# One phase: 21 expert tiles run between the steps of the last group, 18 follow; tokens are ranked group by group

## The chip, the cores and the metric

One core of a Trainium2 chip runs one program. TensorE (PE) multiplies and transposes, VectorE (DVE), ScalarE (ACT) and GpSimd (POOL) work elementwise and on reductions, and each takes its instructions in order. SyncE (SP) issues transfers, POOL issues indirect ones, and ACT can issue plain ones. The metric is the device time of one execution in microseconds (us). Lower is better.

## What is computed

A decoder layer on 32 sequences of 128 tokens, model width 256: a state-space block, cross attention with 8 heads, and a mixture of experts in which each token goes to one of 8 experts beside a shared one. Cut to what matters:

```python
# state space: 512 channels x 16 states, along the 128 tokens of a sequence
h = exp(dt_t * A) * h + dt_t * x_t * B_t;  y_t = sum(h * C_t)
y = (y + x_conv * D) * silu(z);  x = x + y @ W_out
# cross attention: q from layernorm(x), k and v from a context of width 512
x = x + concat(tgt, softmax(q k^T) v) @ W_xo + b_xo
# experts: hn = layernorm(x); e = argmax(hn @ gate_w); score = sigmoid(max logit)
x = x + swiglu(hn; shared) + score * swiglu(hn; expert e)
```

## The kernel before

**Phase A** (`run_groups`) takes the 32 sequences in 8 groups of 4, 512 tokens each. A group's scan is 64 units (16 states x 4 channel chunks). For a unit POOL multiplies (`u`, line 988), ACT makes the decay (line 721), DVE scans (line 887), PE transposes the result (line 559) and DVE accumulates it seven units later (line 894). Between the units of one group each engine runs steps of the neighbouring groups: convolution of the next one, attention and experts' input of the one before. What stands where is set by tables (`PE_SLOT`, `ACT_SLOT`, `DVE_SLOT`, `POOL_SLOT`, `SP_SLOT`): a step is issued at unit 64 x window + slot, and steps wait for each other by semaphores. A step is named as in the tables: `k`, `v`, `q` are projections, `s` scores, `nm` scaling of the softmax, `a` its transposes, `av` weighted values, `o` and `xo` output projections into the residual `x1`, `ln2`, `ln3` norms, `t2`, `t3` transposes of the normed tokens, `g`, `u`, `dn` the shared expert, `lg` the routing logits with their argmax, `xs` the normed tokens times their score, `bx` the bias b_xo added by POOL (line 939). The last group has no neighbour behind it. Its steps after the scan, called the tail here, run alone on the engines.

SP stores `xs` (line 374) and `out` (line 379), reloads the residual for the next group (line 350), stores the one-hot choice of each token (line 371), and after the last accumulation, behind the residual's load in its queue, reads the 12 MB of expert weights into the memory that the scan used (line 389).

**Phase B** (`route_and_run_experts`) starts when all engines have met at the end of phase A. It reads the one-hot table back, counts and ranks all 4096 tokens on DVE (lines 1125 to 1174) and PE (lines 1105 to 1109, 32 products that scatter token numbers into 39 tiles of 128 slots), and then runs 39 tiles, each of one expert: POOL gathers 128 rows of `xs` (line 1071), PE transposes them (1206), multiplies by gate (1223) and up (1230) weights, transposes the activation (1214), multiplies by the down weights (1240), and POOL adds the rows into `out` (1192). Rings of three hold the gathered rows and the results. PE's order for tile j is: transpose rows of j+1, gate j, transpose activation j-1, up j, down j-1.

## Time and profile before

| | us |
|---|---|
| median of 3 runs (lowest to highest) | 1596.04 (1595.49 to 1596.58) |
| the profiled execution | 1592.76 |
| its span, first to last instruction | 1591.0 |
| busy in the span: PE, DVE, ACT, POOL | 1332.6, 1204.3, 910.7, 1071.1 |
| granted clock of PE, mean, as a share of full speed | 0.894 |

The profile gives, for one execution, the busy time of every engine, what ended each idle stretch, and a timeline. Times inside the span are counted from its start. A share of busy time over the whole span mixes stretches with different limits, so the rows below are by stretch.

### The profile page before, as it was taken

Reading aid. Unit: us, or ns where it says so; the run is one execution under the profiler, and the core shown is the slowest. Engines: PE = TensorE matmul, PEld = TensorE weight load, DVE = VectorE, ACT = ScalarE, POOL = GpSimd, SP = SyncE. Lnnn points to the kernel's source line nnn. Section 1 sums busy time; section 2 is a strip of 40 time slices with the busy share of each in tenths; the row PEclk is TensorE's granted clock in tenths of the full one; section 3 lists DMA queues with packets and bytes.
Section 4 is the critical chain, followed back from the end, with each engine's and each line's share of the span. In section 5 each row is a group of like instructions: output and inputs, shape, how many; then the busy total and the mean of one; then the engine's idle time right before and its main releaser. Section 6 shows DMA issues by size and latency. Waiting matters only on the chain. (4 is left out here: it accounts for less than half of the span.)

```text
span 1591.0 us, 23448 instructions
## 1 busy us (share of the span) xinstructions
PE 1332.6 (84%) x6718; PEld 890.2 (56%) x6718; DVE 1204.3 (76%) x1720; ACT 910.7 (57%) x2120; POOL 1071.1 (67%) x915
## 2 busy tenths in 40 slices
PE   5568888997998799789969988996796647999996
PEld 2334655674566557556746755674573435556553
DVE  3899999999999999999999999999951151223221
ACT  3765589569857965886697579456604301222221
POOL 0999898889898887979888898886611001443432
PEclk8577798998999799899979998998997676999998
DMA  6103102021211122121112201121127010222222
GB/s 184 49 34 80 48 29 72 30 73 33 81 49 46 36 72 68 34 81 39 63 34 68 74 28 56 33 81 33 41 92 266 1 31 20 40 44 44 41 45 27
DMA packets 66348, 91.43 MB, mean 57 GB/s; under 512 B 10256, under 2 KB 37904, under 8 KB 66224
## 3 DMA queue, kind: packets, MB, share of 16 engines
q1 hardware_dynamic: 58736, 79.70, 16.1%
q0 software_dynamic: 7488, 10.23, 4.0%
q8 instruction: 59, 0.97, 0.3%
q14 instruction: 65, 0.53, 0.1%
HBM read 75.75 MB, written 14.16 MB: 57 GB/s over the span
## 5 line engine op out<-in xcount | busy, mean ns | idle before, releaser
L988 POOL TENSOR_TENSOR shared<-shared 128x512 f32<-128x512 f32 x512 | 641.1, 1275 | 58.9 <-DVE shared L887 52.3
L887 DVE TENSOR_TENSOR_SCAN shared<-bank,shared 128x512 f32<-128x512 f32 x512 | 622.1, 1215 | 14.9 <-ACT bank L721 9.5
L721 ACT ACTIVATE bank<-shared,a_neg 128x508 f32<-128x508 f32 x512 | 359.4, 705 | 155.3 <-DVE shared L887 155.0
L559 PE MATMUL bank<-ident,shared 128*128 128x128 f32 x2048 | 339.4, 301 | 96.0 <-DVE acc L894 84.9
L559 PEld LDWEIGHTS bank<-ident,shared 128*128 128x128 f32 x2048 | 267.9, 155 | 234.4 <-DVE shared L887 122.0
L894 DVE SCALAR_TENSOR_TENSOR acc<-bank,c_tok,acc 128x512 f32<-128x512 f32 x480 | 351.3, 732 | 19.3 <-PE bank L559 18.0
L1192 POOL DMA_INDIRECT out<-e_y,slot x39 | 61.9, 1586 | 139.8 <-DVE e_y L1305 136.9
L632 ACT ACTIVATE sc<-bank,s_nmax 128x128 f32<-128x128 f32 x256 | 92.6, 390 | 36.9 <-DVE s_nmax L832 36.9
L1267 ACT ACTIVATE e_xT<-e_bank 128x256 f32<-128x256 f32 x39 | 15.0, 384 | 165.2 <-PE e_bank L1206 165.2
L1295 DVE SCALAR_TENSOR_TENSOR e_act<-e_th,e_bank 128x512 f32<-128x512 f32 x39 | 26.8, 688 | 106.9 <-ACT e_th L1278 106.9
L962 POOL TENSOR_TENSOR shared<-shared 128x508 f32<-128x508 f32 (+2 forms) x84 | 96.0, 1143 | 3.0
L404 PE MATMUL bank<-ident,sc 128*128 128x128 f32 x256 | 50.3, 331 | 55.5 <-ACT sc L641 52.0
L641 ACT ACTIVATE sc<-sc,s_rec 128x128 f32<-128x128 f32 x256 | 89.5, 444 | 0.0
L910 POOL TENSOR_SCALAR s_rs<-s_mv 128x4 f32<-128x4 f32 x16 | 3.7, 231 | 121.3 <-DVE s_mv L747 121.3
L1223 PE MATMUL e_bank<-shared,e_xT 128*128 x156 | 77.6, 621 | 4.7 <-issue 3.0
L399 PE MATMUL bank<-shared,w_in 128*128 128x512 f32 x128 | 75.3, 705 | 5.8 <-ACT sc L632 5.1
L399 PE MATMUL bank<-xn1T,w_in 128*128 128x512 f32 x128 | 75.0, 702 | 5.1 <-ACT sc L632 5.1
L1240 PE MATMUL e_bank<-shared,e_actT 128*128 x312 | 73.8, 379 | 0.8 <-ACT e_actT L1284 0.8
L1230 PE MATMUL e_bank<-shared,e_xT 128*128 x156 | 74.0, 597 | 0.0
L1240 PEld LDWEIGHTS e_bank<-shared,e_actT 128*128 128x128 f32 x312 | 59.2, 190 | 25.2 <-issue 19.2
L404 PEld LDWEIGHTS bank<-ident,sc 128*128 128x128 f32 x256 | 35.4, 170 | 66.5 <-issue 61.8
L1071 POOL DMA_INDIRECT e_x<-xs,slot x39 | 38.7, 992 | 46.4 <-DVE slot L1174 31.7
(183 smaller groups left out, 2329.9 us busy)
## 6 DMA issues: line engine op xcount, KB each, us to landing
shared<-b_rows SPq DMA_DIRECT2D x128, 256.0 KB, 3.2
ctx_at<-in_ctxT SPq DMA_DIRECT2D x8, 1024.0 KB, 6.9
shared<-in_x SPq DMA_DIRECT2D x8, 512.0 KB, 3.8
x<-in_x SPq DMA_DIRECT2D x8, 512.0 KB, 3.9
xs<-xn SPq DMA_DIRECT2D x8, 512.0 KB, 3.2
out<-x SPq DMA_DIRECT2D x8, 512.0 KB, 3.0
shared<-in_rt_gate SPq DMA_DIRECT2D x1, 4096.0 KB, 16.3
shared<-in_rt_up SPq DMA_DIRECT2D x1, 4096.0 KB, 26.2
```

The lines of the kernel that those rows point to most:

```text
L399: return nc.tensor.matmul(out, lhsT, rhs, start=first, stop=last)
L404: ins = nc.tensor.transpose(out[:, b * P:(b + 1) * P], src(b), m.ident[:])
L559: ins = nc.tensor.transpose(m.hT[i % HT_BANKS][:, c * P:(c + 1) * P], m.h[:, n % H_RING, c, b * P:(b + 1) * P], m.ident[:])
L632: ins = nc.scalar.activation(m.sc[:, k % ATT_RING, b * P:(b + 1) * P], bank("s", k, g)[:, b * P:(b + 1) * P], ACT.Exp, bias=m.small["nmax" ...
L641: ins = nc.scalar.activation(sc, sc, ACT.Copy, scale=m.small["rec"][:, k * GB + b:k * GB + b + 1])
L721: nc.scalar.activation(m.dA[i % DA_RING].rearrange("p (b t) -> p b t", b=GB)[:, :, 1:P], m.dt[g % 2][:, c, :].rearrange("p (b t) -> p b t" ...
L887: nc.vector.tensor_tensor_scan(m.h[:, n % H_RING, c, :], m.dA[i % DA_RING], m.u[:, i % U_RING, :], 0.0, ALU.mult, ALU.add).then_inc(S["h_r ...
L894: stt(m.acc[:, b, :], m.hT[i % HT_BANKS][:], m.c_tok[g % 2][:, b, n:n + 1], m.acc[:, b, :], ALU.mult, ALU.add).then_inc(S["acc_done"], 1)
L962: tt(cv[:, :, j:P], cv[:, :, j:P], tap[:, :, 0:P - j], ALU.add).then_inc(S["conv_done"], 1)
L988: tt(m.u[:, i % U_RING, :], m.dtx[g % 2][:, c, :], m.bb[:, n % B_RING, :], ALU.mult).then_inc(S["u_ready"], 1)
L1223: ins = nc.tensor.matmul(g_bank[j % 2][:], xT[:, j % 2, k, :], w_gate[:, bass.ds(e * (KD * FF) + k * FF, FF)], start=(k == 0), stop=(k == ...
L1240: ins = nc.tensor.matmul(y_bank[:, 0:D], actT[:, j % 2, k, :], w_down[:, bass.ds(e * (KF * D) + k * D, D)], start=(k == 0), stop=(k == KF ...
```

## The change

Phase B is gone as a phase: its tiles are issued by the same four engines inside `run_groups`.

- **Ranking by group.** After `lg` of a group PE computes, in a new step `rk`, each token's place in its expert's region of a list in HBM (`order`), and DVE turns it into row numbers; POOL writes the token numbers there by four indirect transfers (`sc`, 4 bytes for each of 128 rows). The store of the one-hot table and its reading back are removed.
- **Two sets of tiles.** Seven groups hold 3584 tokens, thus at least 21 full tiles; DVE's `tiles_of(0)` finds them, POOL reads their lists, PE turns the lists (`turn`), and 21 tiles (`EARLY`) run. The 18 that are left take the last group's tokens too; their table is made while tile 14 is on DVE, their numbers at tile 18.
- **In between.** Four tables (`PE_EXPERTS` and so on) say how many pieces of expert work stand ahead of a named step of the last group. On PE all pieces up to the transposes of tile 11 stand before the last group's last `dn`; the rest follows.
- **Memory.** The tiles use the buffers of the scan, and one bank each for gate, up and down products; the transposes of rows and of activations share one. Before, gate, up and activation transposes had two each.
- **Hand-over.** The stores of group 6 and the last residual's load move from SP to ACT, so the weights no longer stand behind them.
- **Bias.** `bx` on POOL is removed; PE adds b_xo in `xo` by one more product of one row.
- **All five slot tables** are new.

```diff
+EARLY = EARLY_GROUPS * GT // P - (E - 1)
+TURN = EARLY - 3
-PE_SLOT = {("z0", 0): -25, ("z", 0): -24, ("z0", 1): -13, ("z", 1): -12, ("y", 0): 0, ("y", 1): 0, ("y", 2): 0,
+PE_SLOT = {("z0", 0): -27, ("z", 0): -26, ("z0", 1): -13, ("z", 1): -12, ("y", 0): 0, ("y", 1): 0, ("y", 2): 1,
...
+PE_EXPERTS = {("t2", 0, 7): 1, ("q", 0, 7): 2, ("q", 1, 7): 3, ("s0", 0, 7): 4, ("s", 0, 7): 6,
...
+                elif name == "rk":
+                    pe.wait_ge(S["onehot"], g + 1)
...
+                    mm(blocks, row, m.region[0:1, :, :], True, False)
+                    mm(blocks, m.before[:], m.oh[:, GB:2 * GB + 1, :], False, False)
+                    for b in range(1, GB + 1):
+                        mm(blocks, m.plus_one.broadcast_to([P, P]), m.oh[:, GB - b:2 * GB + 1 - b, :], False, False)
+                    ins = mm(blocks, row, m.base[0:1, :].unsqueeze(1).broadcast_to([1, GB + 1, E]), False, True)
...
+                    ins = mm(o, m.plus_one[32:33, :].broadcast_to([1, P]), m.b_xo, False, True)
...
+                elif part == 1 and j < TILES:
+                    pe.wait_ge(S["xT_read"], j + 1)
+                    if j == 0:
+                        pe.wait_ge(S["h_ready"], UNITS)
+                        pe.wait_ge(S["last_loaded"], 16 * len(last_loads))
+                    else:
+                        pe.wait_ge(S["g_read"], j)
...
+            def hand_over(name, k, g):
+
+                if (name, k, g) == STORES_AT:
+                    act.wait_ge(S["xs_ready"], GROUPS - 1)
+                    nc.scalar.dma_start(a["xs"][bass.ts(GROUPS - 2, GT)].rearrange("(b p) c -> p b c", p=P), m.xn[:]
+                                        ).then_inc(S["xs_stored"], 16)
...
+                if (name, k, g) == RESIDUAL_AT:
+                    act.wait_ge(S["base_stored"], 16 * (GROUPS - 1))
+                    nc.scalar.dma_start(m.x1[:], a["x"][bass.ts(GROUPS - 1, GT)].rearrange("(b p) c -> p b c", p=P)
+                                        ).then_inc(S["x_res"], 16)
...
-                elif name == "bx":
-                    pool.wait_ge(S["ln2_ready"], GB * (g + 1))
-                    tt(m.x1[:], m.x1[:], m.b_xo[:].unsqueeze(1).broadcast_to([P, GB, D]), ALU.add).then_inc(S["bias_added"], 1)
+                elif name == "sc":
+                    if part == 0:
+                        wait_count(pool, "scattered", 16 * GB * g)
...
+                    nc.gpsimd.indirect_dma_start(a["order"], bass.IndirectOffsetOnAxis(ap=m.place[:, part:part + 1], axis=0),
+                                                 m.token[:, part:part + 1], None).then_inc(S["scattered"], 16)
```

How it moves instructions, at three places. First ACT, at the end of the last group's scan. `s_top` is the tanh of group 6's largest logit, `th_z` and `kv_act` are the gate and the keys of the last group. Before:

```order
L677 ACTIVATE sc<-bank 128x512 [waits s_bank_free0,s_bank_full]
L672 ACTIVATE s_top<-s_mx 128x4 [waits s_top_logit]
L590 ACTIVATE th_z<-bank 128x512 [waits s_y_gated,s_bank_full] x2
L594 ACTIVATE kv_act<-bank,b_src 128x512 [waits s_bank_full]
L668 ACTIVATE xn<-x,s_nb,s_rs 128x256 [waits s_xs_stored,s_rs2]
```

and now:

```order
L851 ACTIVATE sc<-bank 128x512 [waits s_bank_free2,s_bank_full]
L764 ACTIVATE th_z<-bank 128x512 [waits s_y_gated,s_bank_full] x2
L768 ACTIVATE kv_act<-bank,b_src 128x512 [waits s_bank_full]
L846 ACTIVATE s_top<-s_mx 128x4 [waits s_top_logit]
L920 DMA xs<-xn 128x4x256 [waits s_xs_ready]
L924 DMA out<-x 128x4x256 [waits s_bank_free2,s_bank_free3]
L928 DMA x<-in_x 128x4x256 [waits s_base_stored]
L842 ACTIVATE xn<-x,s_nb,s_rs 128x256 [waits s_xs_stored,s_rs2]
```

The tanh moved behind the keys, and the three transfers came in ahead of the norm `xn`.

Second POOL, at the same place: `s_score` and `xn` are the step `xs` of group 6, `order` the list, `th_c` the buffer of the tiles' lists, `s_rs` the start of `ln2` of the last group. It now reads:

```order
L1297 TENSOR_SCALAR s_score<-s_top 128x4 [waits s_top_tanh]
L1301 TENSOR_TENSOR xn<-xn,s_score 128x1024 [waits s_bank_full,s_ln3_ready,s_score]
L1308 IOTA token 128x4 [waits s_scattered]
L1311 DMA order<-token,place 34688x1 [waits s_place_ready,s_tokens]
L1311 DMA order<-token,place 34688x1 x3
L1345 IOTA w_dt 128x1 [waits s_bank_full]
L1346 IOTA w_dt 128x32
L1323 DMA th_c<-order,w_dt 21x128 [waits s_scattered,s_rows]
L1239 TENSOR_SCALAR s_rs<-s_mv 128x4 [waits s_ln2_ready,s_mv2_ready]
```

Before, `s_score`, `xn` and three more gating products stood there and nothing between them and `s_rs`; the four writes, two `IOTA` and the reading of the list came in between.

Third PE, in the tail, from the keys to the first transposes of the softmax. Before (`mask_neg` and `kv_act,q_up` are the scores, `sc` the softmax):

```order
L404 MATMUL bank<-ident,xn 128x128 x3
L399 MATMUL bank<-xnT,w_tgt 128x512 [waits s_bank_free0,s_bank_free2,s_bank_free1]
L399 MATMUL bank<-xnT,w_tgt 128x512 [waits s_bank_free0,s_bank_free2] x3
L399 MATMUL bank<-mask_neg,constants 128x512 [waits s_bank_free1,s_bank_free2,s_mask_neg,s_bank_free0,s_bank_free3]
L399 MATMUL bank<-mask_neg,constants 128x512 x3
L399 MATMUL bank<-kv_act,q_up 128x128 x8
L399 MATMUL bank<-kv_act,q_up 128x128 [waits s_bank_free1]
L399 MATMUL bank<-kv_act,q_up 128x128 x7
L404 MATMUL bank<-ident,sc 128x128 [waits s_normed,s_bank_free3]
```

and now, of the stretch behind the second half of the scores (`ident,acc` transposes rows of a tile, `shared,acc` is a gate or up product, `ident,w_in` the transposes of an activation):

```order
L490 MATMUL bank<-kv_act,q_up 128x128 x7
L712 MATMUL bank<-ident,acc 128x128 [waits s_xT_read,s_x2]
L712 MATMUL bank<-ident,acc 128x128
L675 TENSOR_LOAD w_dt [waits s_g_read,s_xT_read]
L675 ISA x2
L702 ISA
L702 MATMUL bank<-shared,acc 128x512
L702 ISA
L702 MATMUL bank<-shared,acc 128x512
L684 MATMUL bank<-ident,w_in 128x128 [waits s_u_read,s_xT_read]
L684 MATMUL bank<-ident,w_in 128x128 x3
```

An up product and then the first `ident,sc` follow: a tile's pieces stand where the two neighbours stood side by side.

## Rows read from the trace of the kernel before

**Rows 1.** Windows of the span: length, busy (instructions), mean granted clock, DMA share.

```profile
core 0: us, PE busy (x) PEld busy (x) DVE busy (x) ACT busy (x) POOL busy (x), PEclk, DMA share, GB/s
1151.40:1202.70 51.30, 50.52 (x220) 35.04 (x218) 21.79 (x46) 8.42 (x17) 13.51 (x13) 1.00 0.40 143
1202.70:1291.00 88.30, 57.70 (x304) 37.95 (x304) 20.62 (x48) 32.30 (x118) 3.78 (x6) 0.71 0.25 85
1291.00:1333.90 42.90, 16.34 (x70) 15.19 (x70) 15.13 (x36) 0.00 (x0) 4.37 (x9) 0.52 0.09 25
1333.90:1578.80 244.90, 236.46 (x858) 141.81 (x856) 69.78 (x116) 57.42 (x117) 95.84 (x74) 0.99 0.25 40
...
392.00:538.00 146.00, 130.13 (x759) 89.84 (x760) 139.99 (x194) 109.55 (x260) 125.80 (x108) 0.94 0.19 55
```

**Rows 2.** Waits of DVE, 43 to 1152 us: total us, times, longest.

```profile
DVE acc L894 <- PE bank L559: 12.5, 24, 2.8
DVE shared L887 <- ACT bank L721: 9.5, 25, 1.2
...
DVE shared L887 <- POOL shared L988: 4.3, 4, 1.6
```

**Rows 3.** Groups by line, 392 to 538 us: busy us, mean ns, idle before.

```profile
L852 DVE TENSOR_REDUCE s_m<-s_eq 128x4 f32<-128x32 f32 x1 | 0.2, 186 | 0.0
...
L939 POOL TENSOR_TENSOR x<-x,b_xo 128x1024 f32<-128x1024 f32 x1 | 2.4, 2376 | 0.0
```

**Rows 4.** Single lines over the span: duration ns min/median/max, first and last start.

```profile
L988 POOL TENSOR_TENSOR shared<-shared x512: 1255/1273/1315, 41.9 to 1146.1; 128x512 f32<-128x512 f32 x171
...
L1192 POOL DMA_INDIRECT out<-e_y,slot x39: 1552/1587/1641, 1348.3 to 1580.8; - x39
...
L1071 POOL DMA_INDIRECT e_x<-xs,slot x39: 946/988/1242, 1327.3 to 1559.3; - x39
```

**Rows 5.** Timeline around the last hand-over, by engine: start, length, instructions, [idle before].

```profile
1169.08 0.20 ACT L672 ACTIVATE s_top<-s_mx 128x4 f32<-128x4 f32 x1 [5.05 <-DVE s_mx L846]
...
1183.73 0.69 ACT L594 ACTIVATE kv_act<-bank,b_src 128x512 f32<-128x512 f32 x1 [5.25 <-PE bank L399]
...
1174.67 1.89 POOL L975 TENSOR_TENSOR xn<-xn,s_score 128x1024 f32<-128x1024 f32 x1
...
1181.06 0.39 SPq L379 DMA_DIRECT2D out<-x  x1
1184.03 0.37 SPq L350 DMA_DIRECT2D x<-in_x  x1
1184.50 0.92 SPq L389 DMA_DIRECT2D shared<-in_rt_gate  x1
...
1188.03 0.69 DVE L816 TENSOR_TENSOR x<-x,bank 128x512 f32<-128x512 f32 x1 [7.04 <-DMA x<-in_x]
1190.63 0.69 DVE L816 TENSOR_TENSOR x<-x,bank 128x512 f32<-128x512 f32 x1 [1.92 <-PE bank L399]
...
1197.40 0.63 PE L404 MATMUL bank<-ident,xn 128*128 128x128 f32 x4
```

**Rows 6.** Issues of transfers by line: count, KB each, median us to landing.

```profile
shared<-in_rt_down SPq DMA_DIRECT2D x1, 4096.0 KB, 33.2
...
e_x<-xs,slot POOLq DMA_INDIRECT x39, 2.8
```

**Rows 7.** Timeline of PE before and in the tail.

```profile
1190.43 7.07 PE L399 MATMUL bank<-w_src,ctx_at 128*128 128x256 f32 x32
...
1215.10 1.09 PE L404 MATMUL bank<-ident,sc 128*128 128x128 f32 x4 [5.62 <-ACT sc L641]
...
1263.11 1.94 PE L404 MATMUL bank<-ident,xn 128*128 128x128 f32 x8 [6.79 <-ACT xn L668]
```

**Rows 8.** The chain that ended last: start, length, line; gate products of two tiles.

```profile
1429.36 1.96 PE e_bank L1223 x4
...
1550.79 1.98 PE e_bank L1223 x4
```

More of the change, by code:

```diff
@@ L135, in program @@
             if 0 <= group < GROUPS:
-                at = first.get((name, k), window * SLOTS + slot) if group == 0 else window * SLOTS + slot
+                at = moved.get((name, k, group), window * SLOTS + slot)
                 steps.setdefault(at, []).append((name, k, group))
@@ L330, in run_groups, with experts, up_to @@
     k_ap, v_ap = m.kv_act[:, 0:2, :], m.kv_act[:, 2:4, :].rearrange("p a (b f) -> p (a b) f", f=D)
+    w_gate, w_up, w_down = expert_weights(m.shared)
+    def experts(table, step):
+        issued = [0]
+        def up_to(count):
+            while issued[0] < count:
+                step(issued[0])
+                issued[0] += 1
+        return lambda name, k, g: up_to(table.get((name, k, g), 0)), up_to
     with nc.Block() as block:
@@ new lines, in product, with expert_x @@
+            def product(out, lhsT, chunks, w, e, width):
+                for k in range(chunks):
+                    ins = nc.tensor.matmul(out, lhsT[:, k, :], w[:, bass.ds(e * (chunks * width) + k * width, width)],
+                                           start=(k == 0), stop=(k == chunks - 1))
+                return ins
+            def expert_x(j):
+                pe.wait_ge(S[f"x{j % X_RING}"], 16 * (j // X_RING + 1))
+                wait_count(pe, "aT_read", j - 2)
+                wait_count(pe, "xT_read", j)
+                for k in range(KD):
+                    ins = nc.tensor.transpose(m.xT[:, k * P:(k + 1) * P], m.e_x[:, j % X_RING, k * P:(k + 1) * P], m.ident[:])
+                ins.then_inc(S["xT_full"], 1)
@@ L873, in _ @@
+            ahead_of, up_to = experts(DVE_EXPERTS, expert)
             first_stats()
```

619 lines of the change are left out of this document (326 added, 293 removed), and 99 rows, old and new, of tables (ACT_EXPERTS, ACT_SLOT, DVE_SLOT, PE_EXPERTS).

## The prediction, made before the changed kernel ran

> **What bounds the kernel now.** I read the windows of the span first, since they say what is busy where [rows 1]. In one group of the scan phase (392 to 538 us, 146 us) DVE is busy for 140.0, PE for 130.1, POOL for 125.8, ACT for 109.6: DVE bounds the first 1151 us. The scans run from 43.2 to 1151.4. DVE's waits there come to some 43 us in all, most of them short; the largest is for PE's transposes, 12.5 us in 24 waits, then ACT's decay, 9.5 us [rows 2]. From 1151.4 to 1202.7 PE is busy for 50.5 of 51.3 us, with the last group's projections. Then come three stretches in which no engine is full: the tail (88.3 us, PE busy for 57.7 at a mean granted clock of 0.71), the phase change with the routing (42.9 us, PE busy for 16.3 at 0.52), and the 39 tiles (244.9 us, PE busy for 236.5 at 0.99). The last product ends at 1578.8, 12.2 us before the end of the span (1591.0). So 388.3 us lie behind 1202.7, and in 65.6 of them, up to the last product, PE is idle (30.6, 26.6 and 8.4 in the three stretches); the slow clock costs it more on top.
>
> A tile costs PE 6.07 us: gate products of two tiles that lie 20 apart in the chain start at 1429.36 and 1550.79 [rows 8], and 121.43 / 20 = 6.07.
>
> **The change part by part.**
>
> *Scan phase, groups 0 to 6.* DVE gets four small operations of `rk` per group; a small reduction over the same 128x32 took 0.19 us [rows 3], so 4 x 0.19 = 0.8 us, and six groups' worth lie inside the scan: 5 us on the bounding engine, if none of it falls into a wait. PE gets the small products of `rk` and eight of 256 columns for the bias; 32 such products took 7.07 us [rows 7], so 8 x 0.22 = 1.7, and `rk` about 1.5: +3.2 on 130.1, below DVE's 140. POOL loses the bias, 2.4 us [rows 3], and gets four indirect writes per group. The trace has no write of 4 bytes for each of 128 rows; the nearest rows are POOL's gather at 0.99 us and its adding write at 1.59 us an instruction [rows 4]. So 4.0 to 6.4 us, less 2.4, plus small operations: +2 to +4.5 on 125.8. POOL stays below DVE on average, but a write is an interruption in a queue that feeds the scan every 1.8 us. All five tables are new, and what they do to the 43 us of DVE's waits can go both ways. I take +8 us over the phase (5 of DVE's work, 3 of more waits); bounds -4 (a tenth of the waits goes, the operations fall into others) and +25 (6 groups x 4 us, the whole of POOL's growth landing on the scan).
>
> *The last hand-over.* Today `s_top` of group 6 stands early on ACT (1169.08), POOL has `xn` scaled by 1176.56, SP stores it, stores `out` at 1181.06, and issues the residual at 1184.03 and the weights at 1184.50, so that the residual lands at 1188.03 while hardly any weight has moved; `o` 0 and 1 run at 1188.03 and 1190.63 and the transposes `t2` at 1197.40, 6.8 us behind `o` 1 [rows 5]. In the change the tanh stands behind the keys on ACT. Their copy ran at 1183.73 and ends at 1184.4 [rows 5]. So: tanh to 1184.8, POOL's product (1.89 us) to 1187, the store of `xs` at 1187 and of `out` next; the residual is issued once `out` has landed, and takes its own time to land. The weights no longer stand behind these. They wait only for the last accumulation, and start about 1170; their last part takes 33.2 us to land [rows 6], so until about 1204 all three transfers share the queues with 12 MB. The residual's 4 us from the store's issue to `o` 0 today (3.0 from `out` to the residual's issue, 4.0 to its landing) become, at between one and two times these, 7 to 14 behind 1187.7: `o` 0 at 1195 to 1202. A second wait stands beside it: DVE's table of tiles (`tiles_of`, some 20 small operations that each wait for the one before, about 5 us) is ahead of `o` 0 and needs a number list that POOL makes behind `xn` and the four writes, 1187 + 4 x 1.0 to 1.6 = 1191 to 1194, thus 1196 to 1199. I take `o` 0 at about 1200 and `t2` 6.8 + 0.7 us later, 1207, instead of 1197.4: 10 us, and as PE has little to put there it idles and may be given the slower clock for a moment, +2. **+12 us at the start of the tail**; bounds +6 (`o` 0 at 1195: POOL's writes are cheap and the residual isn't slowed) and +18.
>
> The Trainium skill bears on this ("DMA: Bandwidth & Descriptors", section "Queues, rings and completion order"): a DMA engine takes packets from its queues in turn, so a transfer on ACT's queue is not held behind the weights on SP's, but gets a share. By that page the stores take some two times as long and the residual lands at the late end above, near 1202. No row of before shows two such queues at once.
>
> *The weights* for the experts land at about 1204 instead of 1218, before the first tile needs them (at about 1210): nothing.
>
> *From the first `q` to the last product: PE's work.* At full clock the tail's PE work is, by rows at full speed (0.22 us for 256 columns, twice that for 512): `q` 3.4, scores 4.1, softmax transposes 3.8, `av` 1.9, `xo` 6.9, `t3` 0.9, shared gate and up 32 x 0.43 = 13.8, `lg` 1.7, `dn` 6.9: 43.4. The window checks it: 57.7 us at clock 0.71 is 41.0 if all of it scales, 57.7 if none does [rows 1]. Bias 1.7 and `rk` 1.5 make it 46.6. Tiles: 38 x 6.07 + 9.6 for the first and the last (what does not overlap with a neighbour) = 240.3. Together 286.9, if PE never waits and keeps the full clock.
>
> What is idle: *(a)* at the tail's junctions. Today PE waits 5.62 us ahead of the first softmax transposes and 6.79 ahead of `t3` [rows 7], and what it waits for there is chains over DVE and ACT. Now pieces of tiles of 0.5 to 1.8 us stand in these places, but ACT and DVE do the tiles' steps too, in between the softmax's, so the chains get longer. Counted through for each wait I get 9 us; bounds 3 and 40 (the latter if the tiles' operations on ACT and DVE stand in the way as often as they help; PE was idle 30.6 of 88.3). *(b)* the second table: the last group's `sc`, its list read back, `turn`, behind tile 18, and the gathers that wait for these rows. It stands among full tiles: gathers take 2.8 us to land, at most 4.3 [rows 6], and three tiles' rows are ahead. Three late landings of about 1.2 us are in the 20 x 6.07 neighbours today; I take 9 for all of it, bounds 3 and 20. So 286.9 + 18 = **305 us**, bounds 293 and 345.
>
> *From the last product to the end*: 12.2 us as today.
>
> *What is gone*: the phase change and the routing, 42.9 us; the tail's idle time and slow clock, 88.3 - 43.4 = 45 us, of which 18 + 3 come back as above.
>
> **Sum.** 1202.7 + 8 + 12 + 305 + 12.2 = 1540 for the span. The profiled execution took 1.8 us more than its span (1592.76 against 1591.0): **1542 us**, 51 below the profiled run and 54 below the median 1596.04, which itself lies 3.3 above the profiled run; the runs shown spread by 1 us, so the forecast could sit up to 3 higher by that alone. In pieces, the gain is 388.3 - 317.2 = 71 behind 1202.7, less 20 ahead of it.
>
> **Rivals.**
>
> *Cheaper hand-over and scan.* DVE's new work falls into its 43 us of waits, POOL's writes cost nothing on the path, `o` 0 comes at 1195: scan 0 and hand-over +6, thus 1542 - 8 - 6 = 1528; with the low ends of (a) and (b) 1516. For it: 43 us of waits are there to take 5 us of work, and POOL idles for 20 us a group. Against it: the waits are short and many, few are long enough to take four linked operations.
>
> *The scan phase pays for the ranking.* POOL's new transfers stand between `u` products, and every group pays 3 to 4 us: 6 x 4 = 24 in place of 8, thus 1558. For it: POOL is at 86% of the group already, and DVE waited for it 4.3 us in four waits of up to 1.6 [rows 2]. Against it: rings of several buffers lie between them.
>
> *Merging does not fill.* In the tail PE waits now for an attention step, now for a tile's, since each engine takes both in a fixed order: 40 us of idle time in place of 18, thus 1564 to 1567. For it: chains of the softmax go ACT, DVE, ACT, and a late tile piece on ACT delays the next step of the softmax. Against it: both engines are less than half busy there (20.6 and 32.3 of 88.3 us [rows 1]), and 10 tiles add 10 x 1.8 = 18 us to DVE and 15 to ACT, by their busy time in the 39 tiles [rows 1].
>
> *Slower than before.* POOL's indirect writes are slowed by DVE, which is busy 96% of the time in the scan: POOL's queue would take 125.8 - 2.4 + 4T for a group, T being the time of one write. It becomes the bound at T = 5.6 us (146 us a group), and all that the change gains is gone when six groups pay 8.9 us each, at T = 7.9 us, five times the 1.59 of the adding write [rows 4]; at T = 8 the time is 1598. Against it: POOL's own products beside a busy DVE are all between 1255 and 1315 ns [rows 4], and the known writes and gathers ran beside a DVE that was busy for 69.8 of 244.9 us [rows 1]. For it: no indirect transfer ran beside the scan, so no row shows T there. The Trainium skill ("SBUF — State Buffer", section "SBUF: two separate sides") says that DVE and GpSimd share a port as an exclusive lock, and that the descriptors of a transfer issued by GpSimd cannot be written while DVE runs an operation that takes both ports; it gives about 3.1 us in place of 0.62, the same factor of five. By that page T would go towards 8 only if the scan and the accumulation were of that kind; they read one operand from a PSUM bank or stand uniformly beside POOL, and on it alone I would not move the sum.
>
> That the change does not do what it says (the tiles in the tail wait for the weights or the lists, so that they run behind the tail as before): the lists are complete at 1194, the first rows land near 1209; tiles would be late by 5 us, not by 50. I leave it inside the third rival.
>
> **How the numbers follow.** Forecast 0.50 (1530 to 1552), cheaper 0.20 (1515 to 1530), scan pays 0.13 (1552 to 1562), merging does not fill 0.10 (1558 to 1575), slower 0.05 (above 1596), other 0.02. The range takes all the forecast, most of the cheaper case and the scan's, and half of the merging's: 1516 to 1568, which leaves out about 0.15. A measurement of this kernel can tell about 0.2% from no change; 3 us around the old time hold 0.01, above lies 0.06, below 0.93.
>
> **What would show it.** Scan: the last scan `shared` of DVE at 1151 + 8; POOL's write rows (below 2 us or above 5); DVE's waits for POOL. Hand-over: `o` 0 at 1200 and `t2` at 1207, with PE idle for 8 us ahead of it. Tail: PE's idle time between `q` 0 and the last `dn` (9 us or 40) and the granted clock (near 1.0 in place of 0.71). Tiles: gates 6.07 us apart behind the tail, a gap at tile 18. End: 12 us behind the last product. The prediction fails if the scan phase moves by more than 25 us, if single banks of gate and up make a tile's cycle longer than 6.07 (0.3 us on it are 12 us in all), or if the tail's chains over ACT and DVE set its length.

## The result and the profile after

| | us |
|---|---|
| changed kernel, median of 4 runs (lowest to highest) | 1573.4 (1571.37 to 1574.4) |
| kernel before beside it, median of 4 runs | 1595.76 (1594.1 to 1596.58) |
| ratio, with its 95% interval | 0.9863 (0.9847 to 0.9878) |
| span of the profiled execution | 1572.7 |
| forecast | 1542 (1516 to 1568) |

The kernel is faster by 1.4%, where 3.4% was forecast, and the time lies 5 us above the range. The trace after says where the 31 us are. The windows of the changed kernel, in the same columns as [rows 1]; one period of a group, the last hand-over in two parts, then all from the last group's first `q` to the last product, and the end:

```profile
591.10:737.90 146.80, 130.53 (x747) 88.39 (x746) 138.68 (x196) 107.86 (x255) 125.77 (x110) 0.98 0.19 53
...
1174.10:1222.50 48.40, 48.40 (x216) 34.24 (x214) 23.33 (x60) 4.09 (x8) 15.48 (x15) 1.00 0.64 180
1222.50:1252.00 29.50, 6.54 (x19) 3.92 (x19) 3.42 (x13) 4.13 (x8) 5.72 (x8) 0.60 0.73 200
...
1252.00:1559.60 307.60, 288.62 (x1187) 175.49 (x1185) 93.69 (x184) 89.53 (x235) 104.91 (x86) 0.98 0.22 36
...
1559.60:1572.70 13.10, 0.00 (x0) 0.00 (x0) 0.42 (x1) 0.00 (x0) 1.54 (x1) 0.66 0.14 18
```

In a table beside the forecast (the last scan starts at 1174.1, `q` at 1252.0, the last product ends at 1559.6):

| stretch | before | forecast | after | off by |
|---|---|---|---|---|
| up to the last scan | 1151.4 | 1159.4 | 1174.1 | +14.7 |
| last scan to the first `q` | 51.3 | 63.3 | 77.9 | +14.6 |
| `q` to the last product | 376.1 | 305 | 307.6 | +2.6 |
| last product to the end | 12.2 | 12.2 | 13.1 | +0.9 |

The merged part took the length that was worked out: PE busy for 288.6 us (286.9 forecast), idle for 19.0 (18), at a granted clock of 0.98. All but 3.5 us of the miss is ahead of it, in equal halves.

**The scan phase.** Per group of 64 scans, from one group's first scan to the next's, it took 143.3 us before and takes 146.8 now, in each of the five groups in the middle. Waits of DVE, as in [rows 2], from 43 to 1174 us of the changed kernel:

```profile
DVE x L1036 <- PE bank L490: 16.5, 11, 2.2
DVE acc L1221 <- PE bank L731: 13.2, 19, 1.2
DVE shared L1214 <- ACT bank L938: 7.1, 21, 0.6
DVE s_nmax L1052 <- PE bank L490: 6.9, 13, 1.7
DVE shared L1214 <- POOL shared L1379: 6.4, 4, 3.4
DVE x L1034 <- PE bank L490: 5.4, 6, 0.9
```

DVE waits longer for PE's products for the residual: 16.5 us at L1036, `o` and `xo` together, where the kernel before had 5.9 us (`DVE x L816` in its waits). POOL is not it: its writes of the list took it 0.96 to 1.24 us each, at the low end of the bounds, and DVE waited 6.4 us in all for its products. How PE spends a group shows in windows of it, the kernel before first (from the shared gate products to the next group's keys and values; the stretch of the softmax; the rest up to the next gate products):

```profile
727.00:783.00 56.00, 55.77 (x278) 40.75 (x277) 54.23 (x80) 30.99 (x61) 47.20 (x44) 1.00 0.19 57
783.00:837.00 54.00, 40.70 (x272) 27.18 (x271) 51.94 (x68) 49.44 (x140) 48.62 (x40) 0.84 0.11 36
837.00:868.00 31.00, 29.26 (x166) 18.95 (x165) 29.09 (x43) 24.84 (x53) 25.07 (x22) 1.00 0.27 86
```

and the changed kernel:

```profile
740.00:803.00 63.00, 63.00 (x318) 45.97 (x317) 59.94 (x89) 37.04 (x72) 55.89 (x50) 1.00 0.20 53
803.00:855.00 52.00, 37.49 (x265) 23.43 (x263) 49.76 (x67) 48.65 (x145) 44.76 (x39) 0.93 0.12 39
855.00:885.00 30.00, 28.26 (x159) 18.02 (x160) 27.19 (x39) 20.87 (x39) 23.27 (x22) 1.00 0.25 80
```

The mean of a group (PE busy for 128 of 143.3 us) hides that for some 85 of them, from `xo` through the shared expert to the next keys and values, PE has no gap, and idles only around the softmax. I read one average where the trace had two stretches with different limits. (My window of 146 us was also longer than the period: in one period of 143.3 us DVE was busy for 137.5 us, POOL for 123.2.)

**The hand-over.** ACT's queue and PE after the last scan:

```profile
1206.62 0.69 ACT L768 ACTIVATE kv_act<-bank,b_src 128x512 f32<-128x512 f32 x1 [2.84 <-PE bank L490]
1207.20 0.20 ACT L846 ACTIVATE s_top<-s_mx 128x4 f32<-128x4 f32 x1
1209.69 0.38 ACTq L920 DMA_DIRECT2D xs<-xn  x1
1210.17 0.53 ACTq L924 DMA_DIRECT2D out<-x  x1
1230.08 0.39 ACTq L928 DMA_DIRECT2D x<-in_x  x1
...
1238.35 1.29 DVE L1036 TENSOR_TENSOR x<-x,bank 128x512 f32<-128x512 f32 x2 [18.59 <-DMA x<-in_x]
...
1245.76 1.94 PE L495 MATMUL bank<-ident,xn 128*128 128x128 f32 x8 [3.80 <-ACT xn L842]
```

and the issues of transfers, in the columns of [rows 6]:

```profile
shared<-in_rt_down SPq DMA_DIRECT2D x1, 4096.0 KB, 45.8
...
out<-x ACTq DMA_DIRECT2D x1, 512.0 KB, 19.9
x<-in_x ACTq DMA_DIRECT2D x1, 512.0 KB, 8.2
```

Apart from the shift of the whole phase by 22.7 us, the order of events is the forecast's: tanh behind the keys, store at 1210.2 (1187.7 + 22.7 = 1210.4), the table of tiles complete at 1219.8. The 12 MB of weights landed at 1242.9 (1197.1 + 45.8) and their first product ran at 1255.9, so that they cost nothing at that place. But the store of `out` took 19.9 us and the residual 8.2 where the kernel before had 3.0 and 4.0 [rows 5]: 28 us where I had 7 to 14.

### The profile page after: what moved, and what is told of

It reads as the page before. It is cut to its first block, busy times and chain, and to the rows that moved or that the text cites. A ratio compares the mean times of both kernels' runs of the same rounds, so it can differ in the third digit from the quotient of the medians.

```text
span 1572.7 us, 23788 instructions
## 1 busy us (share of the span) xinstructions
PE 1338.0 (85%) x6830; PEld 881.2 (56%) x6830; DVE 1204.9 (77%) x1759; ACT 915.1 (58%) x2120; POOL 1092.5 (69%) x949
## 3 DMA queue, kind: packets, MB, share of 16 engines
q1 hardware_dynamic: 55136, 77.87, 16.5%
## 4 chain that ended last, share of the span: by engine, by line
PE 54%; ACT 15%; issue 7%; DMA 6%; DVE 5%; POOL 2%; ACTq 0%; POOLq 0%; DVEq 0%
PE bank L490 35%; PE bank L731 8%; PE bank L702 6%; ACT sc L806 5%; DMA out<-acc,w_dt 4%; ACT bank L938 3%; ACT sc L815 3%; PE bank L495 3%; DMA out<-x 1%; DVE shared L1214 1%; DVE acc L1221 1%; ACT ctx_at L742 1%; DVE s_nmax L1052 1%; DVE s_st L964 1%; POOL shared L1379 1%
## 5 line engine op out<-in xcount | busy, mean ns | idle before, releaser
L1367 POOL DMA_INDIRECT out<-acc,w_dt x39 | 61.9, 1588 | 170.1 <-DVE acc L1197 141.1
L702 PE MATMUL bank<-shared,acc 128*128 x312 | 151.4, 608 | 4.1 <-issue 4.0
L1186 DVE SCALAR_TENSOR_TENSOR w_in<-w_in,bank 128x512 f32<-128x512 f32 x39 | 26.8, 688 | 90.9 <-ACT w_in L902 90.7
L742 ACT ACTIVATE acc<-bank 128x256 f32<-128x256 f32 x39 | 14.9, 383 | 123.2 <-PE bank L712 123.2
L702 PEld LDWEIGHTS bank<-shared,acc 128*128 128x128 f32 x312 | 54.3, 193 | 48.7 <-issue 48.1
L702 PE MATMUL bank<-shared,xn1T 128*128 x312 | 75.8, 386 | 5.2 <-ACT xn1T L742 5.2
L702 PEld LDWEIGHTS bank<-shared,xn1T 128*128 128x128 f32 x312 | 59.6, 193 | 28.9 <-issue 22.5
L902 ACT ACTIVATE w_in<-bank 128x512 f32<-128x512 f32 x39 | 23.4, 599 | 67.2 <-PE bank L702 67.2
L490 PE MATMUL bank<-xnT,sh_up 128*128 128x512 f32 x128 | 61.8, 593 | 0.0
L490 PE MATMUL bank<-xnT,sh_gate 128*128 128x512 f32 x128 | 60.1, 597 | 2.0 <-ACT xnT L742 2.0
## 6 DMA issues: line engine op xcount, KB each, us to landing
shared<-in_rt_down SPq DMA_DIRECT2D x1, 4096.0 KB, 45.8
```

Source lines behind the costliest of these rows:

```text
L490: return nc.tensor.matmul(out, lhsT, rhs, start=first, stop=last)
L702: ins = nc.tensor.matmul(out, lhsT[:, k, :], w[:, bass.ds(e * (chunks * width) + k * width, width)], start=(k == 0), stop=(k == chunks - 1))
L1367: nc.gpsimd.indirect_dma_start(target, bass.IndirectOffsetOnAxis(ap=m.number[:, j:j + 1], axis=0), m.e_y[:, j % Y_RING, :], None, compute_ ...
```

## The experiments

Ratios are to the kernel before on the same chip, medians of the runs; 1% is 16 us, and the changed kernel's own ratio is 0.9863. A time expected on the changed kernel's scale (1573) is compared by its ratio to 1595.8. "A group" is the distance of two groups' first scans, the middle value of five; within a run the five differ by up to 2.5 us. Each trace is of one execution. The kernels of the first, fourth and fifth row leave the bias out of the result.

| run | ratio (95%) | median us | a group, us |
|---|---|---|---|
| bias left out | 0.9702 (0.9682 to 0.9723) | 1544.7 | 143.6 |
| before, bias on PE | 1.0157 (1.013 to 1.0185) | 1618.9 | 146.3 and 147.9 |
| bias ahead of `q_up` | 0.9805 (0.9778 to 0.9833) | 1560.8 | 145.5 |
| 2.9 us of products ahead of waits | 0.9677 (0.9658 to 0.9696) | 1541.9 | 143.6 |
| 5.9 us of products with `ct` | 0.9998 (0.9981 to 1.0015) | 1591.2 | 150.1 |
| `x` one unit later | 1.0007 (0.9989 to 1.0025) | 1593.4 | 150.3 |
| weights last | 0.993 (0.9904 to 0.9956) | 1578.9 | |
| list behind the residual | 0.9938 (0.9914 to 0.9962) | 1584.7 | |
| stores early | 0.9783 (0.9755 to 0.9811) | 1557.7 | |
| stores early, gate first | 0.9779 (0.9745 to 0.9814) | 1557.0 | |
| no merging | 1.0178 (1.0147 to 1.0208) | 1621.2 | |
| two-operand copy | 0.9843 (0.982 to 0.9867) | 1568.6 | 146.8 |
| sum writes whole numbers | 0.9846 (0.9818 to 0.9874) | 1565.8 | 146.8 |
| combined | 0.969 (0.9672 to 0.9707) | 1543.2 | 146 |
| combined, `rk` in the gap | 0.9759 (0.9739 to 0.9779) | 1554.1 | 147.5 |

### The bias, taken out and put in

```diff
-                        mm(o, m.q_up[:, kk, b * P:(b + 1) * P], m.w_xo[:, KD + kk, :], False, False)
-                    ins = mm(o, m.plus_one[32:33, :].broadcast_to([1, P]), m.b_xo, False, True)
+                        ins = mm(o, m.q_up[:, kk, b * P:(b + 1) * P], m.w_xo[:, KD + kk, :], False, kk == KD - 1)
```

> The changed kernel without the eight products that add the bias b_xo on PE (the bias is left out of the result). Theory (these products, 0.31 us each and not 0.22, stand on PE ahead of the accumulation's transposes and of x<-bank, for which DVE waits 2.5 us a group in place of 1.0): a group takes 145 us in place of 146.8, the scan phase ends 10 us earlier, the tail is 2.5 us shorter, time about 1561. Rival (the order in the new tables causes DVE's waits): a group still takes 146 to 147 us, time 1568 to 1571.

A group falls to 143.6 us, the phase is 22.7 us shorter, and the time 26 us (0.9863 - 0.9702 = 1.6%). DVE's waits at the same places, 43 to 1160 us:

```profile
DVE acc L1220 <- PE bank L730: 8.0, 10, 1.1
...
DVE s_nmax L1051 <- PE bank L490: 4.2, 8, 0.6
DVE x L1035 <- PE bank L490: 1.6, 5, 0.6
```

16.5 us became 1.6, `acc` 13.2 became 8.0 and `s_nmax` 6.9 became 4.2: 22.8 us less in all, as much as the phase became shorter. The theory had the place right and the size too small (10 us expected for the phase, a ratio of 0.978). So all the other edits of the phase (`rk`, the list, new tables) come to 143.6 - 143.3 = 0.3 us a group. Of the 5 us of new DVE work that my forecast counted next to nothing shows in this sum (what that work cost and what the tables gave back is not told apart). The bias, which I counted at nothing, cost 3.2 us in each of these groups.

The same part alone in the kernel before (the other way round: `bx` on POOL replaced by the products, DVE waits for `ln2_ready` and not for `bias_added`):

> The kernel before with this part of the change alone: the bias b_xo added by eight products on PE as the change does it, and not by POOL. Theory (the price is that of the products between av and x<-bank, whatever the order of the other steps): a group takes 146.5 in place of 143.3 us, the scan phase is 20 us longer, the tail 2, time 22 us above before. Rival (only the new tables put DVE's x where it waits for them): within 5 us of before.

It made the kernel before 26.9 us slower, where 22 were expected; DVE waits 23.0 us for `x<-bank`, 5.9 without the products. The new tables are not the cause.

### Is it PE's time, or its place?

First the same bias in fewer products, ahead of the wait for `q_up`:

```diff
                 elif name == "xo":
+                    if not second:
+                        mm(out[:].rearrange("p (b f) -> p b f", f=D), m.plus_one[32:33, :].broadcast_to([1, P]),
+                           m.b_xo.unsqueeze(1).broadcast_to([1, 2, D]), True, False)
                     for kk in range(KD):
                         wait_read(pe, "av", kk, g)
```

> The changed kernel with the bias b_xo still on PE, but as one product of 512 columns for each of the two banks, issued as the first of its bank and ahead of PE's wait for q_up, in place of four of 256 columns a bank behind it. Theory (the eight products cost 3.2 us a group because they lie between av and x<-bank, where PE has no idle time and DVE waits): a group takes 143.6 to 144.5 us in place of 146.8, the phase ends 16 to 22 us earlier, time 1550 to 1555 on the scale on which the changed kernel has 1573. Rival (any work added to PE in this phase costs as much as it takes, wherever it stands): PE has 1.0 us where it had 2.5, so a group takes 145.3 and the time is 1562.

145.5 us: as the rival said. In the trace PE did not wait at that point, so nothing hid the product. The bias's own rows in a group, before this edit and after it:

```profile
L490 PE MATMUL bank<-w_dt,constants 1*128 1x256 f32 x8 | 2.8, 426 | 0.0
```

```profile
L490 PE MATMUL bank<-w_dt,constants 1*128 1x512 f32 x4 | 2.2, 639 | 0.0
```

2.8 us busy cost 3.2, and 2.2 cost 1.9: about one for one. (The profile has two records for each of these products, so "eight products" in my texts are four with eight records; from start to start such a record takes 0.31 us.)

Next, work that nobody reads, in the kernel without the bias. With `ct`, 13 products:

> The kernel without the bias products (143.6 us a group, ratio 0.970), with 13 products of 256 columns put in its place whose result nobody reads, 13 x 0.216 = 2.8 us of PE a group, as much as the bias took, but issued with ct, in the stretch of the softmax where PE idles for 1 to 2 us at a time. Theory (PE has no idle time from xo to the next group's first scores, so that work there lengthens the group one for one, while the stretch around the softmax takes it up): a group takes 143.6 to 144.5, ratio 0.970 to 0.975. Rival (PE work costs what it takes wherever it stands): 146.4 to 146.8, ratio 0.984 to 0.986.

```profile
L490 PE MATMUL bank<-w_in,ident 128*128 128x256 f32 x26 | 5.9, 383 | 0.0
```

Two things were wrong in this run. The 0.216 us were those of one record, so that 13 products took 5.9 us and not 2.8; and `ct` stands behind the last transposes of the softmax, where the stretch without gaps has begun. The group took 150.1 us, +6.5 for 5.9 us. It says nothing for or against free work elsewhere. So again, with the right amount, directly ahead of two waits for the softmax:

```diff
                 elif name == "a":
+                    if k in (1, 2):
+                        for b in range(3):
+                            mm(out[:, 0:D], m.ident[:], m.w_in[:, 0, 0:D], True, True)
                     pe.wait_ge(S["normed"], HEADS * g + k + 1)
```

> The kernel without the bias products (143.6 us a group, ratio 0.970), with three products ahead of each of PE's waits for the second and third transposes of the softmax, whose result is overwritten: by the product that took 5.9 us for 13, these 6 take 2.7 us a group, as much as the bias's. The 13 products behind the last of these transposes cost 6.5 us a group, so one for one; they stood where PE works without a gap. Theory (PE's work is free only in the 50 us of a group in which PE waits for the softmax): a group takes 143.6 to 144.6, ratio 0.970 to 0.976. Rival (PE and DVE are coupled so closely that any PE work costs what it takes): 146.3 or more, ratio 0.986.

```profile
L490 PE MATMUL bank<-w_in,ident 128*128 128x256 f32 x12 | 2.9, 380 | 0.0
```

2.9 us of PE a group, as much as the bias, and a group takes 143.6 us, the same as without them; the ratio is not above that run's. So the price of the bias is its place, a stretch in which PE has no gap. What makes the other place free has two parts that no run separates: the products fill a wait, and the clock is a little higher with them (granted 0.97 from 787 to 839 us, 0.90 without them from 786 to 838).

Would DVE's order have helped?

```diff
-            ("r", 7): 48, ("ct", 0): 52, ("xo", 0): 56, ("xo", 1): 57, ("ln3", 0): 57, ("g", 0): 63,
+            ("r", 7): 48, ("ct", 0): 52, ("xo", 0): 57, ("xo", 1): 58, ("ln3", 0): 58, ("g", 0): 63,
```

> The changed kernel with x<-bank of xo (both parts) and the statistics ln3 one unit of the scan later on DVE. Theory A (DVE's waits of 2.5 us a group for x<-bank come from its place in DVE's order, since the scans behind it stand still): the waits shrink to under 1 us, a group takes about 145.3 in place of 146.8, time 10 us below the changed kernel, ratio about 0.980. Theory B (PE is the bound from av to the next transposes, whatever DVE does meanwhile): DVE's waits move from x<-bank to acc and the group takes 146.5 to 147, ratio 0.986.

Both fell. DVE's wait at `x<-bank` did vanish (1.0 us), but a group takes 150.3 us, 3.5 more: PE now waits for the norm that follows, 10.7 us in six waits, a row that the changed kernel doesn't have, and DVE for PE (25.6 us at `acc` against 13.2, both from 43 to 1174 us):

```profile
PE bank L495 <- ACT xn L842: 10.7, 6, 1.8
```

So the stretch is a chain as well as a full engine: `x`, norm, transposes, then the gate products; a delay at its head comes out as idle time of the engine that had none to spare.

### The last hand-over

```diff
                     wait_full(sp, "o", 1, GROUPS - 2)
+                    sp.wait_ge(S["x_res"], 16 * GROUPS)
                     for dst, src in last_loads:
```

> The changed kernel with one wait more: the 12 MB of expert weights are issued only when the last group's residual has landed. Theory (the stores and the residual share the transfer engines with the weights, which made 19.9 us of the store of out and 8.2 us of the residual): the store lands within 4 us and the residual within 4 more, o 0 comes at about 1220 in place of 1238, t2 at 1228; the weights, issued at about 1218 in place of 1192, take 40 us, so that tile 0's gate product, at 1256 in the changed kernel, comes at 1258. Time 1570 to 1578. Rival (ACT's queue is slow by itself): the store still takes some 20 us and the residual 8, o 0 stays at 1238, the weights come 45 us later and the time is above 1590.

```profile
out<-x ACTq DMA_DIRECT2D x1, 512.0 KB, 4.1
x<-in_x ACTq DMA_DIRECT2D x1, 512.0 KB, 10.3
```

The store takes 4.1 us without the weights, so the weights beside it made it 19.9. `o` 0 comes at 1221.3, but the weights now start there, and PE stands 21.0 us for them ahead of tile 0: the time is 0.7% longer than the changed kernel's, 7 us above what the theory gave (0.993 is 1585 on its scale). The residual still took 10.3 us. The list's writes ran beside it here (in the changed kernel they had landed by 1228.5, before the residual's issue at 1230.1, so its 8.2 us there are not theirs). With them held back until it has landed (on top of the last edit):

```diff
+                    if part == 0 and g == GROUPS - 2:
+                        pool.wait_ge(S["x_res"], 16 * GROUPS)
                     nc.gpsimd.indirect_dma_start(a["order"], bass...
```

> As the kernel with the weights behind the residual, and group 6's four writes of the list on POOL wait until the residual has landed. With the weights out of the way the residual still took 10.3 us to land (4.0 in the kernel before), while the four writes were under way. Theory (writes of 4 bytes for each of 128 rows hold up a plain load that runs beside them): the residual lands in 4.0 to 4.5 us, though the time gets longer, 1580 to 1590, since the table of tiles stands behind the writes. Rival (the residual is slow for another reason, as the queue on ACT or work of its own): again 8 us or more.

```profile
x<-in_x ACTq DMA_DIRECT2D x1, 512.0 KB, 3.8
```

3.8 us, and the time as expected (0.9938 is 1586). Four writes of 128 times 4 bytes hold up a load of 512 KB beside them by 6 us. They did harm once more, in the merged tail of the changed kernel, where I had not looked for it. The last group's four writes, then a tile's adding write and the gather of another tile, with PE's longest wait in that part:

```profile
1371.65 0.96 POOL L1311 DMA_INDIRECT order<-token,place  x1 [0.30 <-issue]
1372.91 1.59 POOL L1367 DMA_INDIRECT out<-acc,w_dt  x1 [0.30 <-DVE acc L1197]
1374.81 1.00 POOL L1337 DMA_INDIRECT acc<-xs,w_dt  x1 [0.30 <-issue]
...
1383.38 0.69 PE L712 MATMUL bank<-ident,acc 128*128 128x128 f32 x2 [5.39 <-DMA acc<-xs,w_dt]
```

Issued right behind the writes, which took 5.4 to 10.0 us to land, the adding write took 10.2 us (3.6 to 4.0 elsewhere) and the gather 8.5 (2.8 as a rule). No run moves these writes, so that they are the cause is read from the trace and not shown.

Then ways to use it. The tanh and `xs` ahead of the gating and the stores with them (`ACT_MOVED`, `POOL_MOVED`, `RESIDUAL_AT`):

```diff
-STORES_AT, RESIDUAL_AT = ('lg', 0, 6), ('lg', 0, 6)
+STORES_AT, RESIDUAL_AT = ('lg', 0, 6), ('k', 0, 7)
-ACT_MOVED = {("dt.0", 2, 0): 0, ("dt", 2, 0): 0, ("dt.0", 3, 0): 1, ("dt", 3, 0): 1}
+ACT_MOVED = {("lg", 0, 6): UNITS + 7, ("dt.0", 2, 0): 0, ("dt", 2, 0): 0, ("dt.0", 3, 0): 1, ("dt", 3, 0): 1}
+POOL_MOVED["xs", 0, GROUPS - 2] = UNITS + 7
```

> The changed kernel with the tanh of group 6's largest logit (ACT) and the product xs (POOL) ahead of the last group's gating, and the two stores issued there; the residual's load stands behind the keys. Theory (contention with the weights sets how long a store takes, the place of the tanh when it starts): out is issued at 1199.6 in place of 1210.2, still takes about 20 us, the residual 8; o 0 at 1229 in place of 1238, time 1573 - 9 = 1564. If something else holds o 0 (the table of tiles, which is complete at 1219.7), the time is the same as far as that: no earlier than 1220. Rival (the place of the tanh does not matter since all of it ends with the weights' load at about 1242): o 0 at 1236 to 1238, time 1572.

`out` issued at 1199.6 took 11.1 us and the residual 15.4 (20 and 8 expected), `o` 0 came at 1226.3, 12 us earlier, and the time is 0.8% shorter. On top, the weights in two parts:

> As the kernel with the early stores, and the weights in two parts: the 4 MB of the gate are issued at 1192 as before, the 8 MB of up and down only when the residual has landed; tile 0's gate product waits for its part alone, its up product for the rest. Theory: out lands within 10 us of 1199.6 and the residual 4 later, about 1213; o 0 then waits only for the table of tiles (1219.7), t2 comes at 1227 in place of 1245.8, up and down land at about 1241. Time 1573 - 18 = 1555, bounds 1550 and 1562. Rival (the load of 40 us is the bound, wherever the stores stand): tile 0's up product waits for weights, 1565 or more.

`o` 0 came at 1218.6 as the theory had it, and then PE stood for 5.7 us at the first up product, since it waited for the down weights too:

```profile
1249.64 3.78 PE L706 MATMUL bank<-shared,acc 128*128 x4 [5.67 <-DMA shared<-in_rt_down]
```

The ratio is that of the early stores alone, 1560 on the scale of the 1555 expected and inside its bounds: what the residual gained, the first up product lost again. That one wait is mine and can be split.

### What merging is worth

All four tables of expert pieces emptied but for what makes the early tiles' table ahead of the last routing:

> The changed kernel with no piece of a tile between the last group's steps: tables of the early tiles are made ahead of the last routing, all 39 tiles run behind the tail. Theory (merging fills PE's idle time and keeps its clock): the tail alone takes 85 to 95 us again with PE idle for some 30 of them at a clock near 0.7, and the tiles 248 behind it, so from the first q to the last product 340 in place of 304 us; time 1573 + 36 = 1609, bounds 1600 and 1620. Rival (the gain came from having no phase change, not from filling): at most 10 us above the changed kernel.

From the first `q` (1250.9) to the last product (1604.8) it takes 354 us where the merged kernel takes 308, 14 more than expected, and the time, 1624 on the changed kernel's scale, is above its bounds (1600 to 1620). The tail alone:

```profile
1250.40:1343.00 92.60, 63.45 (x328) 40.53 (x326) 24.09 (x69) 32.53 (x118) 5.13 (x10) 0.72 0.01 2
```

PE idles for 29 us at 0.72 again, and the first rows of a tile come 13.0 us late. Filling is worth 46 us here. The change saves 68.5 us between the first `q` and the last product (376.1 to 307.6), 46 by filling and the other 22 by having no phase between the tail and the tiles, and pays 49 ahead of it; without filling it is 1.8% slower than the kernel before.

### A copy that waits

The last operation of `rk` on DVE copies four numbers in each partition and took 0.80 to 0.83 us in the scan phase. One of them, on DVE, and what POOL did meanwhile (three products of about 1.24 us, the second of which ends at 336.1):

```profile
335.34 0.82 DVE L1088 CAST place<-s_place 128x4 uint32<-128x4 f32 x1
```

```profile
333.62 3.73 POOL L1379 TENSOR_TENSOR shared<-shared 128x512 f32<-128x512 f32 x3
```

It ends at 336.16, with POOL's second product (336.13). The last one, with no product on POOL, took 0.17 us. All eight (duration in ns, least, median, most):

```profile
L1088 DVE CAST place<-s_place x8: 171/815/826, 335.3 to 1366.9; 128x4 uint32<-128x4 f32 x8
```

Another operation in its place:

> The changed kernel with the last operation of rk on DVE (the copy of place into whole numbers, 0.82 us where POOL computes and 0.17 us where it idles) replaced by one that reads two operands and gives the same numbers. Theory (the copy waits until POOL's running product of u has ended, since it is of a kind that needs what POOL holds; one with two operands, as the scans', does not): about 0.2 us each, 0.6 us a group on DVE, 4 us over the scan phase, time 1569 where the changed kernel has 1573. Rival (the cast to uint32 is slow by itself): again 0.7 to 0.8 us and the same time.

```profile
L1088 DVE SCALAR_TENSOR_TENSOR place<-s_place x8: 161/806/824, 335.2 to 1366.1; 128x4 uint32<-128x4 f32 x8
```

Still 0.81 us, and a group of 146.8. That is no proof of a slow conversion, since both kinds can wait for the same reason. With the sum writing the numbers itself:

> The changed kernel with the last two operations of rk on DVE made one: the sum over the experts writes whole numbers itself, and the copy is gone. The copy took 0.82 us beside a computing POOL and 0.17 us beside an idle one, and again 0.81 us as an operation with two operands. Theory (a copy, and an operation with two operands from SBUF, wait for POOL's running product; a sum does not, which took 0.19 us in the same place): the sum still takes 0.19 us, DVE has 0.9 us less of work a group, which its waits for PE take up in part; a group takes 146.0 to 146.8, time within 5 us of the changed kernel, whose ratio to before is 0.986. Rival (writing uint32 is what takes 0.6 us): the sum takes 0.8 us.

```profile
L1087 DVE TENSOR_REDUCE place<-s_eq x8: 186/186/186, 332.5 to 1363.8; 128x4 uint32<-128x32 f32 x8
```

0.186 us every time, uint32 written all the same. So the copy and the operation with two SBUF operands wait for POOL's product, and the sum does not. The Trainium skill says this ("SBUF — State Buffer", section "SBUF: two separate sides"): the pair of ports that DVE and GpSimd share is an exclusive lock, which a DVE operation needs in a two-port mode, or with two SBUF inputs beside a GpSimd operation that reads SBUF; these three rows agree with it. And the 0.9 us of DVE's work that went away each group changed a group by nothing (146.8): DVE's work does not bound the changed kernel. Whether it bounds the kernel without the bias products no run tells.

### Together

> The changed kernel with the bias product ahead of q_up, the early tanh and stores, rk of group 6 one window earlier (its writes of the list before the residual's load and not beside it), and the weights in three parts (gate at once, up and down behind the residual, each waited for alone). Additive: 1.35 us a group and one or two of tail from the bias (ratio 0.9805 against 0.9863 alone), 12 us from the stores (0.978 alone), 5 to 8 from t2 at about 1214 instead of 1226 in a phase that is 7 us shorter, no wait for weights at the first up product. Ratio about 0.966 to 0.970, 50 us below before. If the load of 40 us of the weights is the bound instead: ratio 0.973.

0.969, inside the theory's 0.966 to 0.970: 50 us below the kernel before and 1.7% below the changed one. With up and down weights waited for each on its own, the wait at the first up product is gone. The list's writes, meant to come ahead of the residual, still ran beside it (issued from 1206.5 on, the residual at 1206.9), and it took 6.9 us. `o` 0 comes at 1215.9 in place of 1238.4. One more step, `rk` of groups 0 to 5 moved to the softmax's stretch (PE slot 70 to 90, DVE slot 77 to 96):

> The combined kernel with rk of groups 0 to 5 moved on PE and DVE from the stretch without a gap (beside the last shared products) to that of the softmax's waits of the next group. Theory (as for the run beside this one): rk takes 1.9 us of PE a group, a group takes 144.2 where the combined kernel takes 146, so 6 x 1.8 = 11 us, ratio 0.962 where that has 0.969. Rival: no more than 3 us, ratio 0.967 to 0.971.

It made it slower, 0.976. In the trace DVE has a new wait, for PE's ranking products:

```profile
DVE s_eq L1090 <- PE bank L494: 12.8, 6, 3.2
```

Even where added work costs PE nothing, it is not free for whoever reads its result in order, and DVE's slot was set ahead of when PE gets to it. Later slots were not tried.

## Why the prediction was wrong, step by step

- **What bounds the kernel: wrong, and the root of the first half of the miss.** "DVE bounds the first 1151 us", by a group's mean. The runs show that PE is full for about 85 us of each group of 143: work on PE in that stretch costs about one for one (3.2 us for 2.8, 1.9 for 2.2, 6.5 for 5.9), work ahead of its waits nothing, and, in the changed kernel, 0.9 us less on DVE nothing.
- **The bias: "+3.2 on 130.1, below DVE's 140", thus nothing: wrong.** It cost 3.2 us a group, 22.7 us over the phase and 3 (by the ratios) to 6 (by the two traces) behind it. Without it the phase ends at 1151.4 as before, so of the forecast's 8 us for the rest of the change nothing is left.
- **POOL's writes: right as work of POOL, and their effect on other transfers not foreseen.** 0.96 to 1.24 us each, near the gather's row; DVE's waits for POOL's products went from 4.3 to 6.4 us over the whole phase. The landing, up to 14.2 us, and what lands beside them had no term.
- **Hand-over, the order of events: right. "At between one and two times these": wrong.** Store and residual took 19.9 + 8.2 us, four times the 7 of before. The load of 12 MB made the store slow (4.1 us without it) and it was still landing, until 1242.9, beside the residual (8.2 us); the list's small writes are enough to slow the residual alone (10.3 against 3.8). The second wait that I named, the table of tiles, was over at 1219.8 and set nothing. +26.6 instead of +12. The weights themselves landed 51 us behind their first issue, where the kernel before took 40; the forecast counted the last part's 33.2 us from the first issue. Nothing waited for them, so that the term (nothing) held.
- **Turns between queues: half a share each, wrong.** The Trainium skill ("DMA: Bandwidth & Descriptors", section "Queues, rings and completion order") says that a DMA engine takes turns between the queues for which it has work. That store and weights share is what the trace shows; my reading of it as half a share each, a factor of two, the trace does not bear out: the factor was five (19.9 against 4.1 us), and nearly three for the store in the run with early stores (11.1).
- **The merged tail: the length right, the idle time in part by luck.** 307.6 for 305, and a tile takes 6.10 (eight of them between the gate products at 1490.22 and 1539.04). The idle 19.0 us are 5.7 for ACT's steps (9 forecast), 8.7 for late rows (9 forecast) and some 4 of short issue waits ahead of gate products that had no term. Of the 8.7 only 3.3 lie where the forecast put them, around the second table; 5.4 are the one wait for the gather behind the last group's writes of the list.
- **The rivals.** "The scan phase pays for the ranking" had the phase at the right length (24 us) by the wrong mechanism: it was not the list, but the bias. Merging filled as it should. The lock between DVE and POOL exists in this kernel, but on 0.6 us a group and not on the writes.
- **The chances.** The phase's +22.7 lay inside its bound of 25, the hand-over's +26.6 beyond its bound of 18, and the range was made as though the two would not come together.

What stays open: how the weights' load turns 4 us into 20, whether by turns of the queues or by the memory, no run tells apart; how writes of so few bytes slow a load; and what DVE's and POOL's new work in the scan phase would cost without the new tables.

## What to carry to other kernels

Cut the period of a loop into stretches before calling an engine the bound: an engine that is busy for 90% of a period can be full for 60% of it, and that is where an added product is paid in full. When work has to be added, put it ahead of a wait of the same engine, and look who reads its result next. A small transfer that others wait for should not be issued while a large one, or many tiny writes, are under way. Here, putting the large load behind it traded one wait for a longer one (0.7% slower), and issuing the small transfers 10 us earlier gained 0.8%.

## What was not expected of the hardware

- A DVE copy of 128x4 took 0.82 us beside POOL's products and 0.17 without one; a sum of the same output took 0.186 in both.
- Four indirect writes of 128 times 4 bytes stretched a 512 KB load from 3.8 to 10.3 us; a 12 MB load stretched a 512 KB store from 4.1 to 19.9 us. A gather right behind four such writes took 8.5 us to land and not 2.8.
- A product of one row by 256 columns takes 0.31 us a record from start to start, where full ones of 256 columns take 0.22 (32 in 7.07 us): a row of one partition was not cheaper on PE.
